# Self attention of four items: row blocks of one item between the column blocks of the item before, one score buffer for each kind

**Profile.** How to read it: one execution, slowest core, us unless ns; L and a number is a source line. 1 busy time by engine, 2 the same in 40 slices (tenths; PEclk the granted TensorE clock), 3 DMA queues, 4 the chain that set the end, 5 groups by cost and what they waited for, 6 DMA issues and landing times.

```text
span 1237.9 us, 19562 instructions
## 1 busy us (share of the span) xinstructions
PE 975.1 (79%) x8410; PEld 587.5 (47%) x8426; DVE 622.4 (50%) x1041; ACT 551.5 (45%) x1081; POOL 9.6 (1%) x16
## 2 busy tenths in 40 slices
PE   4989999989746765687699799954676679669897
PEld 3565455544502333276556374530333348546556
DVE  3443200114596886736830626289586763770423
ACT  2314233322622773545566252550574364647454
POOL 3000000000000000000000000000000000000000
PEclk9979899999856997798789998965797789789999
DMA  8100000000000000000000000000000000000000
GB/s 223 52 1 1 1 1 1 1 1 1 1 0 1 2 1 0 1 1 1 1 2 3 1 1 17 2 0 1 1 1 1 0 1 1 2 1 3 1 2 17
DMA packets 13444, 10.74 MB, mean 9 GB/s; under 512 B 11120, under 2 KB 12272, under 8 KB 12848
## 3 DMA queue, kind: packets, MB, share of 16 engines
q1 hardware_dynamic: 13360, 9.51, 2.7%
HBM read 8.46 MB, written 1.05 MB: 8 GB/s over the span
## 4 chain that ended last, share of the span: by engine, by line
PE 56%; DVE 33%; ACT 8%; issue 1%; DMA 1%; SPq 0%; DVEq 0%; ACTq 0%
DVE MX L1639 13%; PE BANK L969 9%; PE BANK L1159 6%; DVE R L1697 5%; PE RING L1145 5%; PE RING L937 4%; PE RING L1096 4%; PE BANK L659 2%; PE RING L666 2%; PE BANK L1110 2%; PE RING L1046 2%; PE RING L882 2%; PE RING L826 2%; DVE R L1703 2%; PE BANK L661 2%; PE RING L921 1%
## 5 line engine op out<-in xcount | busy, mean ns | idle before, releaser
L1639 DVE TENSOR_REDUCE MX<-RING 128x4 f32<-128x1024 f32 (+2 forms) x192 | 216.7, 1171 | 29.0 <-PE RING L826 16.3
L1325 ACT ACTIVATE R<-RING 128x1024 f32<-128x1024 f32 (+1 forms) x112 | 104.5, 961 | 187.2 <-PE RING L942 159.6
L882 PE MATMUL RING<-R,Q 64*128 64x512 bf16 (+2 forms) x352 | 94.5, 588 | 81.7 <-DVE MX L1639 68.6
L1350 ACT ACTIVATE R<-RING,QSC 128x1024 f32<-128x1024 f32 x64 | 71.2, 1113 | 124.8 <-PE RING L942 124.8
L937 PE MATMUL RING<-Q,R 64*128 64x256 bf16 (+1 forms) x640 | 98.2, 357 | 35.6 <-ACT R L1350 31.1
L1688 DVE TENSOR_TENSOR ON<-BANK,RS 128x256 f32<-128x256 f32 x32 | 13.6, 425 | 186.2 <-ACT RS L1332 186.2
L969 PE MATMUL BANK<-R 128*32 128x256 f32 (+1 forms) x1152 | 85.1, 378 | 12.2 <-ACT R L1369 5.6
L1159 PE MATMUL BANK<-CB 128*128 128x512 bf16 x235 | 91.5, 389 | 0.0
L1396 ACT ACTIVATE HALVES<-RING 64x8 f32<-64x8 f32 x255 | 43.7, 171 | 101.3 <-PE RING L1145 101.3
L882 PEld LDWEIGHTS RING<-R,Q 64*128 64x128 f32 (+1 forms) x352 | 25.4, 153 | 133.4 <-DVE MX L1639 56.6
L1697 DVE TENSOR_TENSOR R<-R,RING 128x2048 uint8<-128x2048 f32 x32 | 73.2, 2287 | 26.6 <-PE RING L1046 26.6
(11 more groups left out here) (230 smaller groups left out, 1551.2 us busy)
## 6 DMA issues: line engine op xcount, KB each, us to landing
W<-in_weights SPq DMA_DIRECT2D x1, 1920.0 KB, 7.6
CB<-in_cb SPq DMA_DIRECT2D x1, 1224.0 KB, 8.9
XS<-in_xT SPq DMA_DIRECT2D x1, 1024.0 KB, 6.1
R<-in_maskT SPq DMA_DIRECT2D x2, 512.0 KB, 6.9
out<-XS SPq DMA_DIRECT2D x8, 128.0 KB, 2.0
W<-in_weights SPq DMA_DIRECT2D x1, 768.0 KB, 9.3
CX<-in_ctxT SPq DMA_DIRECT2D x2, 256.0 KB, 3.8
R<-in_mask SPq DMA_DIRECT2D x1, 512.0 KB, 4.0
```

What stands on the lines that cost most here:

```text
L882: last = mm(dst, q[side, t * P:(t + 1) * P], km[side, g * 512:g * 512 + n], start=True, stop=not a.mask)
L1325: fn(to, of, ACT.Exp, scale=scale_of(a, a.groups[gi])).then_inc(*sig["exp"].one(l))
L1350: fn(PT_HALF[:, k % 2, g * 1024:(g + 1) * 1024], RING[0][:, :], ACT.Exp, scale=scale_of(a, a.groups[0])).then_inc(*sig["exp"].one(l))
L1639: v.tensor_reduce(dst, src, AX.X, ALU.max).then_inc(*sig["rowmax"].one(l))
```

**Old kernel.**

- time, median of 3 runs: 1241.08 us (1239.1 to 1241.78)
- profiled execution: 1239.72 us, span 1237.9 us
- TensorE (PE) busy: 975.1 us, 79%
- VectorE (DVE) busy: 622.4 us, 50%
- ScalarE (ACT) busy: 551.5 us, 45%

**Reference program.**

```python
def _alibi_bias(n_q, n_k, heads, dtype):
    slopes = 2.0 ** (-8.0 * jnp.arange(1, heads + 1, dtype=jnp.float32) / heads)
    dist = jnp.abs(jnp.arange(n_q)[:, None] - jnp.arange(n_k)[None, :]).astype(jnp.float32)
    return (-slopes[:, None, None] * dist).astype(dtype)

def _sdpa(q, k, v, bias=None):
    scores = jnp.einsum('bhnd,bhmd->bhnm', q, k) / jnp.sqrt(jnp.asarray(HD, q.dtype))
    if bias is not None:
        scores = scores + bias
    attn = jax.nn.softmax(scores, axis=-1)
    return jnp.einsum('bhnm,bhmd->bhnd', attn, v)
...
qkv = x @ qkv_w.T + qkv_b
q, k, v = jnp.split(qkv, 3, axis=-1)
q, k, v = (_split_heads(q), _split_heads(k), _split_heads(v))
bias = _alibi_bias(ST, ST, H, x.dtype)
sa = _merge_heads(_sdpa(q, k, v, bias)) @ self_out_w.T + self_out_b
x = _layernorm(x + sa, ln1_g, ln1_b)
```

**Modification.** Self attention becomes one loop of five passes. In pass p each step holds a row block of item p and a column block of item p-1, two steps later than the row block; `parts`, `pack` and `values` of item p+1 and `unpack` of item p-1 keep their places between them. The first pass has row blocks alone, the last has column blocks alone. Row blocks always use score buffer 0 and column blocks score buffer 1, where before both kinds alternated between the two. The work itself, and the other stages, stay as they are. `exps` is the body of the old `cols` of ScalarE, moved. The lists of stage functions, left out here, gain the name `col`.

```diff
@@ -138,31 +138,24 @@
     for i in range(4):
         e.pack(0, i)
     e.values(0)
-    for l in range(LANES):
-        more = l + 1 < LANES
-        e.rows(a, l, a.row_groups[:1])
-        if more:
-            e.parts(l + 1)
-        e.rows(a, l, a.row_groups[1:2])
-        if l:
-            e.unpack(l - 1, 0)
-        e.rows(a, l, a.row_groups[2:3])
-        if l:
-            e.unpack(l - 1, 1)
-        for i in range(4):
-            e.rows(a, l, a.row_groups[3 + i:4 + i])
-            if more:
-                e.pack(l + 1, i)
-        e.rows(a, l, a.row_groups[7:])
-        if more:
-            e.values(l + 1)
-    for l in range(LANES):
-        for c in range(a.chunks):
-            e.cols(a, l, c)
-            if c < 2 and l == 0:
-                e.unpack(LANES - 1, c)
-            if c == 0 and l:
-                e.sums(a, l - 1)
+    blocks = len(a.groups)
+    for p in range(LANES + 1):
+        more = p + 1 < LANES
+        for i in range(blocks + 2):
+            if p < LANES and i < blocks:
+                e.rows(a, p, a.row_groups[i:i + 1])
+            if more and i == 0:
+                e.parts(p + 1)
+            if p and i < 2:
+                e.unpack(p - 1, i)
+            if more and 3 <= i < 7:
+                e.pack(p + 1, i - 3)
+            if p and i >= 2:
+                e.col(a, p - 1, i - 2)
+            if p >= 2 and i == 4:
+                e.sums(a, p - 2)
+            if more and i == blocks:
+                e.values(p + 1)
     e.flush(a)
     e.sums(a, LANES - 1)
 
...
@@ -867,7 +860,7 @@
                         pe.wait_ge(*sig["km"].next("pe", ALL))
                     if a.quant and not a.cross and t == 0:
                         pe.wait_ge(*sig["km" if l == 0 else "kmb"].next("pe", l))
-                    r = ring("rowmax", l)
+                    r = ring("rowmax", l, 0 if a.alibi else None)
                     if a.alibi:
                         for hh in range(2):
                             both = [(4 * g + 2 * hh + b, r[:, 512 * b + 256 * hh:512 * b + 256 * hh + S]) for b in range(2)]
@@ -992,10 +985,7 @@
                     last.then_inc(*sig["den"].one(l))
 
             def cols(a, l, ch):
-                if ch == 0 and a.alibi:
-                    sig["repacked"].next("pe", l)
-                    pe.wait_ge(*sig["repacked"].next("pe", l))
-                elif ch == 0:
+                if ch == 0:
                     pe.wait_ge(*sig["mt"].next("pe", l))
                 for gi in range(ch * a.step, (ch + 1) * a.step):
                     r = ring("exp", l)
@@ -1003,6 +993,17 @@
                 if pending:
                     consume(a)
                 pending.append((l, ch))
+
+            def col(a, l, gi):
+                if gi == 0:
+                    sig["repacked"].next("pe", l)
+                    pe.wait_ge(*sig["repacked"].next("pe", l))
+                r = ring("exp", l, 1)
+                scores(a, l, gi, r).then_inc(*sig["cols"].one(l))
+                if gi % a.step:
+                    if pending:
+                        consume(a)
+                    pending.append((l, gi // a.step))
 
             def flush(a):
                 consume(a)
...
@@ -1303,26 +1304,30 @@
                 moved(0, l, i, BANK[l], "repacked")
 
             def rows(a, l, groups):
-                skip(len(groups))
+                skip(0 if a.alibi else len(groups))
 
             def scale_of(a, units):
                 if a.quant:
                     return QSC[:, int(a.quant) - 1:int(a.quant)]
                 return 1.0 if a.alibi and units[0] % 2 else a.scale
 
+            def exps(a, l, gi, of):
+                n = len(a.groups[gi]) * a.cols
+                if a.alibi:
+                    to = PT_SELF[:, gi % 4, :]
+                else:
+                    to = (PT_L0 if a.hd == 16 else PT)[:, l, gi * n:(gi + 1) * n]
+                if n == 512:
+                    to, of = to.rearrange("p (b q) -> p b q", b=2), of.rearrange("p (b q) -> p b q", b=2)[:, :, 0:S]
+                act.wait_ge(*sig["cols"].next("act", l))
+                fn(to, of, ACT.Exp, scale=scale_of(a, a.groups[gi])).then_inc(*sig["exp"].one(l))
+
             def cols(a, l, ch):
                 for gi in range(ch * a.step, (ch + 1) * a.step):
-                    n = len(a.groups[gi]) * a.cols
-                    r = ring()
-                    if a.alibi:
-                        to = PT_SELF[:, gi % 4, :]
-                    else:
-                        to = (PT_L0 if a.hd == 16 else PT)[:, l, gi * n:(gi + 1) * n]
-                    of = r[:, :]
-                    if n == 512:
-                        to, of = to.rearrange("p (b q) -> p b q", b=2), of.rearrange("p (b q) -> p b q", b=2)[:, :, 0:S]
-                    act.wait_ge(*sig["cols"].next("act", l))
-                    fn(to, of, ACT.Exp, scale=scale_of(a, a.groups[gi])).then_inc(*sig["exp"].one(l))
+                    exps(a, l, gi, ring()[:, :])
+
+            def col(a, l, gi):
+                exps(a, l, gi, RING[1][:, :])
 
             def inverse(l, den, k, log):
 
...
@@ -1629,7 +1634,7 @@
             def rows(a, l, groups):
                 nk, hg = a.keys, min(a.heads, 1024 // a.keys)
                 for t, g in groups:
-                    r = ring()
+                    r = RING[0] if a.alibi else ring()
                     dve.wait_ge(*sig["rows"].next("dve", l))
                     src = r[:, :].rearrange("p (b x) -> p b x", b=2)[:, :, 0:hg * nk // 2].rearrange("p b (h k) -> p b h k", k=nk)
                     if a.alibi:
```

More of the change, by code:

```diff
@@ L254, with __init__ @@
 class Stages:
-    def __init__(self, base, context, rows, turn, cols, sums, flush, parts, pack, unpack, values, self_keys, block, half_den, invert, convert,
+    def __init__(self, base, context, rows, turn, cols, col, sums, flush, parts, pack, unpack, values, self_keys, block, half_den, invert, convert,
                  spread, outs, fours, fours_end, inner, second, fed,
@@ L259, in __init__ @@
         self.base, self.context = base, context
-        self.rows, self.turn, self.cols, self.sums, self.flush = rows, turn, cols, sums, flush
+        self.rows, self.turn, self.cols, self.col, self.sums, self.flush = rows, turn, cols, col, sums, flush
         self.parts, self.pack, self.unpack, self.values, self.self_keys = parts, pack, unpack, values, self_keys
@@ L1112, in second @@
                     last.then_inc(*sig["center" if final else "proj"].one(l))
-            e = Stages(base, context, rows, turn, cols, sums, flush, nothing, pack, unpack, values, nothing, block_, half_den, invert, convert,
+            e = Stages(base, context, rows, turn, cols, col, sums, flush, nothing, pack, unpack, values, nothing, block_, half_den, invert, convert,
                        spread, outs, fours, fours_end, inner, second, nothing,
@@ L1382, in fed @@
                 tables()
-            e = Stages(base, context, rows, nothing, cols, sums, nothing, parts, pack, unpack, nothing, self_keys, block_, nothing, invert, convert,
+            e = Stages(base, context, rows, nothing, cols, col, sums, nothing, parts, pack, unpack, nothing, self_keys, block_, nothing, invert, convert,
                        nothing, nothing, fours, nothing, inner, nothing, fed,
@@ L1735, in inner @@
                 last.then_inc(*sig["gated"].one(l))
-            e = Stages(base, context, rows, turn, cols, sums, nothing, parts, nothing, nothing, values, self_keys, nothing, nothing, invert, nothing,
+            e = Stages(base, context, rows, turn, cols, nothing, sums, nothing, parts, nothing, nothing, values, self_keys, nothing, nothing, invert, nothing,
                        spread, outs, fours, fours_end, inner, nothing, nothing,
```

**Effect.** The edit cost 3.2% of the run time.

The changed kernel takes 1280.07 us (median of 4 runs, 1278.01 to 1283.34), the kernel before 1241.43 us beside it. The ratio is 1.0317, with a 95% interval of 1.0291 to 1.0343: slower by 39 us. The prediction was 1265 us, with a range of 1244 to 1288.

A forecast was written before the change was run, and what follows sets the result against it. It took row maxima to hold the row phase and TensorE work to fill the column phase; 113 us for 103 gave +10 per group, +20 in all, plus +4 for the clock: 1265 us, range 1244 to 1288.

The forecast's parts named there:

- Slower, because a block has to wait until the block before it has been read: Single score buffer: second row block waits for maximum (1.9 us), column pair takes 4.0 us for 2.86; chance of slower 0.82.
- The three middle passes gain little: Passes with both kinds of block: two at 26.5 us each for 27, third 22 for 23.5; single slots eat the overlap.
- The two ends lose 12 us per group: First pass, rows alone, 17 us for 12; last pass, columns alone, with unpacking and flush, 21 for 13.5.
- +4 us more for the clock: Column work: TensorE busy two thirds of the stage, as in the row phase, so some low clock there; +4 us.
- The way to the other side: Handshakes overlap better: middle passes about 20 us each; three passes gain some 18, ends lose 12; 1229 us; faster 0.13.

**Why the prediction was right on the side, and what it mis-sized.**

The main cause of the 39 us is that each kind of block has one score buffer where it had two. With the old order and only that part of the change, the kernel took 1327.9 us (1.0693 of the time before). With the new order and both buffers in turn for both kinds it took 1246.7 us (1.0035). With both parts, the change, it took 1280.1 (1.0317). So single buffers cost 86 us by themselves, the interleaving takes 47 of them back, and by itself it costs about 4. The forecast had the side and the mechanism, but its sum came short: 24 us lost where 39 were measured, and 113 us per group where 121.4 and 120.6 were taken. Both parts of the sum below were too small, the two ends by 4.8 us in the first group and the three middle passes by 3.6.

- **"Slower, because a block has to wait until the block before it has been read": right.** The forecast put a pair of column blocks alone at 4.0 us for 2.86; the trace shows 4.15, with a wait of 1.12 us for the exponential in it. A step is one row block and one column block. In the middle passes the forecast put two steps with packing at 5.6 us; the trace shows two of 5.61, from 632.55 to 638.16.
- **"The three middle passes gain little": right in kind, 3.6 us too low, and for one more reason than was given.** They were put at 26.5, 26.5 and 22 us and took 27.7, 28.5 and 22.4. The clock was 0.88 in the first two. The reason given, that a single buffer makes each step wait, is part of it. The forecast held the maxima to be what limits the rows; but in the kernel before, TensorE's waits in the row phase of the first group were 7.2 us for maxima and 9.1 where maxima are turned (5.7 for ScalarE's copy, 3.4 for a bank that VectorE reads), and after the change the waits of this second kind were still 8.3 us. They lie at the start of a pass, where the chain maximum, splitting, copy, turning, copy holds up the first column block for 7.8 us with only three row blocks beside it. With the last two column blocks of the older item and their sums put into that place they cost 0.6 us instead of 4.15, partly because the clock then didn't fall, and the stage went from 121 to 112 us. Moving the splitting to the end of the pass before gave only 4 us in the traces and 6 in the kernel, hardly clear of noise: the wait for the copy fell from 7.2 to 1.5 us, and that for the maxima grew from 13.3 to 16.9, as VectorE then had the splitting ahead of a maximum.
- **"The two ends lose 12 us per group": the term that was mis-sized.** They were put at 17 and 21 us and took 18.5 (12.1 before) and 24.3 (13.1 before), so they lost 17.6. The sum took them at full clock. In the first pass the clock was 0.63. From the first matmul of a row block to the start of its maximum 1.08 us passed at the low clock (582.59 to 583.67), and 0.65 at full clock (619.40 to 620.05), so a row block came every 2.36 us (582.59 to 584.95) for the 1.9 forecast. In the last pass TensorE waits 1.1 us twice for the copies of the turned maxima and then four times for exponentials; its first pair of column blocks runs at the low clock from its second block on and takes 6.3 us (673.80 to 680.08), where a later pair takes 4.15.
- **"+4 us more for the clock": too small.** TensorE's busy time for the same work grew by 4.1 us in the first group and 4.9 in the second (88.73 for 83.82), so 9 us in all. The forecast took TensorE to be busy for two thirds of the stage; its own figures give 86 of 113 us, and the trace shows 90 of 121, three quarters. The clock was 0.63 in the first pass, where 7 of 8 row blocks waited for a maximum, and 0.68 in the row phase of the old order on single buffers, where 31 of 32 did. It was 1.00 in the fourth pass, which has work of both kinds and no splitting, and where 6 of 16 blocks waited. The page "TensorE: Matmul & The Clock Gate" of the Trainium skill, in "A second HAM failure mode: psum-queue depth-cycling", tells of such short idle times between groups of matmuls switching the clock back and forth; the trace agrees in the last pass, with 0.28 and 0.42 us for two matmuls of a column block, but the fourth pass kept the full clock in spite of waits of up to 1.1 us.
- **The way to the other side** supposed middle passes at TensorE's own time, 20 us, and so 1229 us. A middle pass with packing and all 16 blocks took 24.4 us at best (20.6 of them busy, at a clock of 1.00), with the last column blocks of an item moved into the next pass; no arrangement that was run was faster than the kernel before.

A third score buffer wasn't tried. By the Trainium skill, "PSUM — Partial Sum Buffer", "Specifications (TRN2)", there are eight banks of 2 KiB in a partition. This kernel's two score buffers take two banks each and the four items one each, so all are in use, as this kernel declares them. No run here shows what a third would bring.

**What to carry to other kernels.**

Before two phases are interleaved, count buffers, not only busy time: two phases that each turn over two buffers become, merged, two that turn over one each, and wherever the other kind of work is missing (the first pass, the last, the tail of each) the producer stands still for the whole of the consumer's read (1.12 us for an exponential of 1.02). Handing both buffers to both kinds in turn cost nothing where the kinds alternate (76.5 us in the three middle passes for 78.6) and keeps the double buffering at the ends; here that alone was worth 35 of 39 us. Idle time at the start of an item's chain can be filled in part by work of an older item put exactly there, not by work that depends on the chain itself; here that was worth 15 us on single buffers and about 4 on shared ones. And read which wait holds the phase that is to be hidden: here more than half of it was a chain of copies and bank reads, which interleaving leaves in place.

**What the runs showed that was not expected.**

- In the first pass of the changed kernel a row block that followed a wait of 0.36 us and one that followed 1.32 came at the same distance from the block before, 2.36 us (with and without the transposes of packing between): the cadence was set by row block, maximum and handshake, and the packing, 1.04 us at the low clock, cost no time there.
- TensorE's clock was 1.00 in the fourth pass of the changed kernel, with an idle share of 24% (22.41 us, 17.10 busy) and waits of 1.1 us at most, and 0.63 in the first, with 36% (18.47 us, 11.73 busy), waits of up to 1.8 us in it and one of 2.0 us just before it. What separates the two was not isolated.
- Interleaving on two buffers taken in turn, with the last column blocks of an item moved into the next pass, left TensorE's idle time where it was: 101.23 - 82.89 = 18.3 us in the second group, for 101.45 - 83.82 = 17.6 before. In the first group the waits for maxima were 6.4 us for 7.2 before and those at the turning 7.4 for 9.1, and column blocks now waited 4.0 us for 0.2: column work stood beside the row blocks and yet hid little of their waits.
